# Both LSTM recurrences: the new cell and its tanh are kept in PSUM, the cell is written a second time to SBUF

## The chip, the cores and the metric

One core of one Trainium2 chip. The metric is the device time of one execution in microseconds: 794.75 us before, the median of 3 runs (794.42 to 795.66).

## The reference, cut to what matters

A batch of 8 images and 8 texts becomes 192 tokens of 64 features each. Image patches go through a small attention, text ids through a hashed embedding. A layer norm follows, then a sequence model of three LSTMs with 128 hidden units: one forward and one backward over the 192 tokens, whose last states together form a latent, and a decoder that gets this latent as its input in each of 192 steps. After a projection, a residual and a second layer norm, an MLP with token selection gives the output. The LSTM step, with z = x W + b + h U:

```
i, f, g, o = split(z, 4)
c = sigmoid(f) * c + sigmoid(i) * tanh(g)
h = sigmoid(o) * tanh(c)
```

Each step of a recurrence needs the h of the step before it, so its 192 steps are serial. Forward and backward don't need each other.

## The kernel before, in words

**Layout.** Hidden units lie on the 128 partitions, the batch of 8 in the columns, so that a state is a tile of 128x8. A sigmoid is written as (tanh(z/2) + 1)/2, so that ScalarE uses tanh alone, and factors of 2 are moved into weights and scales; the cell is kept doubled.

**Stages.** Up to about 123 us the tokens are made. The encoder then runs both directions side by side (d = 0 forward, d = 1 backward), in chunks of 16 rounds: chunk 0 written out, the others in loops. The decoder runs one recurrence (d = 0), again in chunks of 16 steps; beside chunk k it does the MLP of chunk k - 1, one small piece per step (`mlp(u, k)`). Selection and the store end the kernel.

**One step of direction d**, and who does it:

- PE (`recur`): z gets h times U. h is split into a half-precision part `ha` and a rest `hb`; 8 matmuls need `ha` alone (the high ones), 4 need `hb` (the low ones, behind a wait for `hb`). The last of the first three low ones releases the gates g, f, i, the fourth the gate o. The inputs of the next step (`inputs`, or `seed` in the decoder) are put into the same PSUM bank as soon as the gates are read.
- ScalarE (`step`): tanh of g, f, i from PSUM into `G` (L873), tanh of o (L876), then, once the new cell is there, its tanh into `tc` (L878).
- VectorE: `products` (L1118) multiplies (f, i) with (c, g) in one instruction, since `G` holds the cell beside the gate g; `cell` (L1124) adds the two halves, and the result goes into the other parity's slot of `G`; `scaled_o` (L1130) makes `osc` from the gate o; `state_high` (L1137, L1138) multiplies `osc` with `tc` twice, once into `ha` in half precision, once in full (into `H`, in the decoder into `hist`); `state_low` (L1143) subtracts: `hb`.

**Order.** Each engine runs its instructions in the order in which they are written, and semaphores join the engines. Each producer counts its own semaphore up by one a step, and the readers wait for a count. Of two waits ahead of one instruction, one is carried by the instruction; the second is a queue instruction of its own, which the profile shows at the line of that wait (L1136 for the wait on `osc` ahead of `ha`). In the encoder VectorE takes the directions in turn: `state_high` of one, `products` of the other, `state_low` of the one, `cell` and `scaled_o` of the other.

**PSUM.** Eight banks. The gates of d = 0 are in `zA` and `zB`, those of d = 1 in `p_a` and `p_small`. `p_x0` and `p_x1` serve the image and text stages; in the decoder the MLP uses `p_x1` for its second product (L719 to L721) and `p_x0` for a transpose (L725), which ScalarE copies out (L908). During the encoder both lie idle.

Of the kernel before, what the change touches and what calls it, by code (L numbers as in the profile page):

```python
# [23 lines left out]
ALU = mybir.AluOpType  # L24
ACT = mybir.ActivationFunctionType
AX = mybir.AxisListType

B, D, W = 8, 64, 64
# [9 lines left out]
CC = CH_T * B  # L38
# [46 lines left out]
def build(nc, x, ids, table, hashw, packa, packb, out):  # L85
    with ExitStack() as ctx:
        def sb(name, shape, dt=F32):
            return ctx.enter_context(nc.sbuf_tensor(name, shape, dt))

        def psum(name):  # L90
            return ctx.enter_context(nc.psum_tensor(name, [128, 512], F32))

        def sem(name):
            return ctx.enter_context(nc.semaphore(name))
# [5 lines left out]
        def A(name, rows=128):  # L100
            return ca[0:rows, PA[name][0]:PA[name][1]]

        def Bc(name, rows=D):
            return cb[0:rows, PB[name][0]:PB[name][1]]
# [55 lines left out]
        G = [sb(f"G{d}", [128, 2, 5, B]) for d in range(2)]  # L160
        prod = [sb(f"prod{d}", [128, 2, B]) for d in range(2)]
        osc = [sb(f"osc{d}", [128, B]) for d in range(2)]
        tc = [sb(f"tc{d}", [128, B]) for d in range(2)]
        H = [sb(f"H{d}", [128, B]) for d in range(2)]
        ha = [sb(f"ha{d}", [128, B], F16) for d in range(2)]
        hb = [sb(f"hb{d}", [128, B], F16) for d in range(2)]
# [15 lines left out]
        parts = sb("parts", [128, CC])  # L182
        ab = sb("ab", [128, CHUNKS * 128])
# [9 lines left out]
        zA, zB, p_small, p_a, p_b, p_x0, p_x1, p_t = [psum(n) for n in (  # L193
            "zA", "zB", "p_small", "p_a", "p_b", "p_x0", "p_x1", "p_t")]
        p_x = [p_x0, p_x1]
# [3 lines left out]
        s_x = [sem("s_x0"), sem("s_x1")]  # L199
        xt_copied = [sem("xt_copied0"), sem("xt_copied1")]  # L200
        L = {n: [sem(f"s_{n}{d}") for d in range(2)] for n in (
            "zgfi zo gates ogate prod cell osc tanhc ha hfull hb".split())}
        S = {n: sem("s_" + n) for n in (
            "xr qsum qp_mm qp qm qk_mm qk score_mm score negmax exp rsum xt_mm pt_mm pt y_mm yrow yt_mm y c_mm cmask ctxv ctxb "
            "o_mm h1 wq cen sq var root bc_mm xs xk_img x_img xk_txt xc_txt x_txt hash hidx gath txt tt_mm tt_copy weights memset "
# [24 lines left out]
        tcols = h1T[:, T_IMG * B:TOK].rearrange("d (t b) -> d b t", b=B)  # L230


        z_bank = (zA, p_a)
        o_bank = (zB, p_small)

# [218 lines left out]
        def _(pe):  # L454
            def mm(o, l, r, start=True, stop=True):
                return pe.matmul(o, l, r, start=start, stop=stop, skip_group_check=True)  # L456
# [240 lines left out]
            def mlp(u, k):  # L697

                if u == 1:
                    mm(p_t[0:D, 0:CC], A("Wo"), hist[:, :]).then_inc(S["f_mm"], 1)  # L700
                elif u == 2:
                    pe.wait_ge(S["h2"], k + 1)
                    mm(p_small[:, 0:CC], Bc("center"), h2[:, :]).then_inc(S["fcen"], 1)
                elif u == 3:
                    pe.wait_ge(S["fsq"], k + 1)
                    mm(p_a[:, 0:1], sq[:, :], Bc("mean")[:, 0:1]).then_inc(S["fvar"], 1)
                elif u == 6:

                    pe.wait_ge(S["newton"], 12 * k + 12)
                    mm(p_a[:, CC:2 * CC], rstd[:, :].broadcast_to([128, 128]), A("ident")).then_inc(S["fbc"], 1)  # L710
                elif u in (7, 8):
                    h = u - 7
                    pe.wait_ge(S["xn"], k + 1)
                    mm(p_b[:, h * 128:h * 128 + 128], Bc("w1", 65)[:, h * 128:h * 128 + 128], xn[:, :]).then_inc(S["u_mm"], 1)
                elif u == 9:
                    mm(p_a[:, 256:256 + CC], Bc("wr", 65), xn[:, :]).then_inc(S["r_mm"], 1)
                elif u == 11:
                    pe.wait_ge(S["ug"], k + 1)
                    mm(p_x1[:, 0:CC], A("w2a"), ug[:, 0:128], stop=False)  # L719
                elif u == 12:  # L720
                    mm(p_x1[:, 0:CC], A("w2b"), ug[:, 128:256], start=False).then_inc(S["y2_mm"], 1)  # L721
                elif u == 13:
                    pe.wait_ge(S["bt"], k + 1)
                    pe.wait_ge(S["at"], k + 1)
                    pe.transpose(p_x0[:, 0:CC], parts[:, :], A("ident")).then_inc(S["ab_mm"], 1)  # L725

            def dec_body(k, behind, extra={}):
                for u in range(CH_T):
# [39 lines left out]
        def _(act):  # L768
# [102 lines left out]
            def step(d, t, par):  # L871
                act.wait_ge(L["zgfi"][d], t + 1)
                act.activation(G[d][:, par, 1:4, :], z_bank[d][:, 0:3 * B].rearrange("p (g b) -> p g b", g=3), ACT.Tanh,  # L873
                               scale=Z_ACT).then_inc(L["gates"][d], 1)
                act.wait_ge(L["zo"][d], t + 1)
                act.activation(G[d][:, par, 4, :], o_bank[d][:, 0:B], ACT.Tanh, scale=Z_ACT).then_inc(L["ogate"][d], 1)  # L876
                act.wait_ge(L["cell"][d], t + 1)
                act.activation(tc[d][:, :], G[d][:, 1 - par, 0, :], ACT.Tanh, scale=0.5).then_inc(L["tanhc"][d], 1)  # L878

            def enc_body(c, extra=None):  # L880
                for u in range(CH_T):
# [9 lines left out]
            def mlp(u, k):  # L891

                if u == 1:
                    act.wait_ge(S["fcen"], k + 1)
                    act.activation(sq[:, :], p_small[0:D, 0:CC], ACT.Square).then_inc(S["fsq"], 1)
                    act.copy(cen[:, :], p_small[0:D, 0:CC]).then_inc(S["cenc"], 1)
                elif u == 7:
                    act.wait_ge(S["u_mm"], 2 * k + 2)
                    act.activation(usq[:, :], p_b[:, 0:256], ACT.Square).then_inc(S["usq"], 1)
                elif u == 8:  # L900
                    act.wait_ge(S["r_mm"], k + 1)
                    act.copy(wrow[:, bass.ds(k * CC, CC)], p_a[:, 256:256 + CC]).then_inc(S["wrow"], 1)
                elif u == 9:
                    act.wait_ge(S["uin2"], k + 1)
                    act.activation(uth[:, :], uin2[:, :], ACT.Tanh, scale=GELU_S).then_inc(S["uth"], 1)
                elif u == 12:
                    act.wait_ge(S["ab_mm"], k + 1)
                    act.copy(ab[:, bass.ds(k * 128, 128)], p_x0[:, 0:CC]).then_inc(S["ab"], 1)  # L908

            def dec_body(k, behind):  # L910
                for u in range(CH_T):
# [14 lines left out]
        def _(v):  # L926
# [185 lines left out]
                    image_low(2, EARLY, IMG_CHUNKS)  # L1112


            def products(d, t, par):

                v.wait_ge(L["gates"][d], t + 2)
                v.scalar_tensor_tensor(prod[d][:, :, :], G[d][:, par, 2:4, :], 1.0, G[d][:, par, 0:2, :], ALU.add,  # L1118
                                       ALU.mult).then_inc(L["prod"][d], 1)

            def cell(d, t, par):

                v.wait_ge(L["prod"][d], t + 1)
                v.scalar_tensor_tensor(G[d][:, 1 - par, 0, :], prod[d][:, 0, :], 0.5, prod[d][:, 1, :], ALU.mult,  # L1124
                                       ALU.add).then_inc(L["cell"][d], 1)

            def scaled_o(d, t, par):

                v.wait_ge(L["ogate"][d], t + 2)
                v.tensor_scalar(osc[d][:, :], G[d][:, par, 4, :], 1.0, 0.5 * H_SCALE, ALU.add,  # L1130
                                ALU.mult).then_inc(L["osc"][d], 1)

            def state_high(d, t, h_out):

                v.wait_ge(L["tanhc"][d], t + 1)
                v.wait_ge(L["osc"][d], t + 1)  # L1136
                v.tensor_tensor(ha[d][:, :], osc[d][:, :], tc[d][:, :], ALU.mult).then_inc(L["ha"][d], 1)  # L1137
                v.tensor_tensor(h_out, osc[d][:, :], tc[d][:, :], ALU.mult).then_inc(L["hfull"][d], 1)  # L1138

            def state_low(d, t, h_out):  # L1140

                v.wait_ge(L["hfull"][d], t + 1)
                v.tensor_tensor(hb[d][:, :], h_out, ha[d][:, :], ALU.subtract).then_inc(L["hb"][d], 1)  # L1143

            def enc_body(c, ahead, extra=None):

                for u in range(CH_T):
                    t, par = c * CH_T + u, u % 2
                    state_high(0, t, H[0][:, :])
                    products(1, t, par)  # L1150
                    state_low(0, t, H[0][:, :])
                    cell(1, t, par)
                    scaled_o(1, t, par)
                    if extra is not None:
                        extra(u)
                    state_high(1, t, H[1][:, :])
                    if ahead or u < CH_T - 1:
                        products(0, c * CH_T + (u + 1), 1 - par)
                    state_low(1, t, H[1][:, :])
                    if ahead or u < CH_T - 1:  # L1160
                        cell(0, c * CH_T + (u + 1), 1 - par)
                        scaled_o(0, c * CH_T + (u + 1), 1 - par)

            products(0, 0, 0)
            cell(0, 0, 0)
            scaled_o(0, 0, 0)
            enc_body(0, True, last_chunk)
# [213 lines left out]
```

## Time and profile before

| | us |
|---|---|
| median of 3 runs | 794.75 (794.42 to 795.66) |
| the profiled execution | 793.97 |
| its span in the profile | 792.2 |
| PE busy | 635.1 (80%) |
| VectorE (DVE) busy | 530.7 (67%) |
| ScalarE (ACT) busy | 355.3 (45%) |
| GpSimd (POOL) busy | 107.8 (14%) |

The span runs from the first to the last instruction of the core; the execution's own time is 1.8 us longer. Busy time is the sum over an engine's instructions and says little here: the matmuls are short and their ends are modelled, and engines that wait for each other in turn are each busy for a part of the step. PE's granted clock is 0.50 (1.2 GHz) throughout both recurrences. What is to be read is who waits for whom, and for how long, within one step.

### The profile page before, as it was taken

To read this page: it belongs to the slowest core of one execution; us is meant where nothing else is said; L and a number is where in the kernel's file an instruction comes from. 1 tells how busy PE (TensorE), PEld (TensorE's weight loads), DVE (VectorE), ACT (ScalarE), POOL (GpSimd) and SP (SyncE) were. 2 spreads that over 40 slices of the span, in tenths; PEclk is the share of its full clock that TensorE was granted. 3 is DMA by queue.
4 is the path that set the end of the run, shared out by engine and by line. 5 is a ranking of instruction groups with operands and counts; after the bars stand their busy time and mean duration, and the time that the engine had idled before them with its cause. 6 is when DMAs were issued, how large, how long until landed. Compare 5 with 4: busy or idle time off the path is not lost.

```text
span 792.2 us, 32768 instructions
## 1 busy us (share of the span) xinstructions
PE 635.1 (80%) x11908; PEld 548.0 (69%) x11908; DVE 530.7 (67%) x3787; ACT 355.3 (45%) x1986; POOL 107.8 (14%) x275
## 2 busy tenths in 40 slices
PE   4989947899999999999999757677767766777763
PEld 3777736799999999999998645555555555555552
DVE  3677687777777777777777656556656665665564
ACT  3876643455555555555555423333333333333330
POOL 7789230000000000000000001101110111011101
PEclk9999975555555555555555555555555555555555
DMA  8431000000000000000000000000000000000000
GB/s 327 131 115 53 0 1 3 3 4 2 0 0 0 0 0 0 0 0 0 0 0 2 3 2 1 1 0 0 0 0 0 0 0 0 0 0 0 1 1 21
DMA packets 7143, 13.28 MB, mean 17 GB/s; under 512 B 2429, under 2 KB 2429, under 8 KB 6974
## 3 DMA queue, kind: packets, MB, share of 16 engines
q1 hardware_dynamic: 5534, 12.00, 4.5%
q0 software_dynamic: 768, 0.53, 0.3%
q8 instruction: 26, 0.43, 0.2%
q10 hardware_dynamic: 800, 0.20, 0.1%
q14 instruction: 15, 0.12, 0.1%
HBM read 12.33 MB, written 0.39 MB: 16 GB/s over the span
## 4 chain that ended last, share of the span: by engine, by line
issue 81%; PE 8%; POOL 4%; DVE 4%; DMA 1%; POOLq 1%; ACT 1%; SPq 0%; DVEq 0%; ACTq 0%
PE p_b L456 2%; PE zA L456 2%; POOL rt L444 2%; PE zB L456 1%; DMA ca<-packa 1%; POOL ru L444 1%; PE p_x L467 1%; POOL rstd L444 1%; DVE ctxb L973 1%; DVE cmask L965 1%; DVE ctxv L970 1%; POOLq L443 1%; DVE beats L1247 0%; PE p_a L467 0%; PE p_t L509 0%
## 5 line engine op out<-in xcount | busy, mean ns | idle before, releaser
L878 ACT ACTIVATE tc<-G 128x8 f32<-128x8 f32 x576 | 120.1, 209 | 218.2 <-DVE G L1124 218.2
L1137 DVE TENSOR_TENSOR ha<-osc,tc 128x8 f16<-128x8 f32 x576 | 96.3, 167 | 111.4 <-ACT tc L878 111.0
L456 PE MATMUL zA<-ha,Ua 128*128 128x8 f16 x1152 | 113.2, 174 | 55.6 <-DVE ha L1137 49.1
L1118 DVE SCALAR_TENSOR_TENSOR prod<-G 128x16 f32<-128x16 f32 x576 | 100.7, 175 | 77.7 <-ACT G L873 75.6
L456 PEld LDWEIGHTS zA<-ha,Ua 128*128 128x128 f16 x1152 | 80.9, 104 | 91.0 <-DVE ha L1137 83.0
L873 ACT ACTIVATE G<-zA 128x24 f32<-128x24 f32 x384 | 72.9, 190 | 135.8 <-PE zA L456 133.4
L456 PE MATMUL zA<-ha,Ul 128*128 128x8 f16 x1152 | 105.7, 168 | 0.0
L1124 DVE SCALAR_TENSOR_TENSOR G<-prod 128x8 f32<-128x8 f32 x576 | 96.2, 167 | 6.6
L1130 DVE TENSOR_SCALAR osc<-G 128x8 f32<-128x8 f32 x576 | 94.4, 164 | 0.0
L456 PE MATMUL zA<-hb,Ua 128*128 128x8 f16 x1152 | 92.7, 175 | 0.5
L444 POOL TENSOR_TENSOR rt<-rstd 128x1 f32<-128x1 f32 x36 | 6.9, 193 | 631.2 <-DVE rstd L1199 629.3
L456 PEld LDWEIGHTS zA<-ha,Ul 128*128 128x128 f16 x1152 | 85.4, 108 | 0.0
L456 PE MATMUL zA<-zcs,ident 128*128 128x24 f16 x384 | 44.4, 192 | 49.6 <-ACT G L873 48.8
L456 PE MATMUL zA<-XK,WK 128*128 (+1 forms) x576 | 67.0, 173 | 7.7 <-DVE XK L1073 7.7
L456 PEld LDWEIGHTS zA<-zcs,ident 128*128 128x128 f16 x384 | 25.6, 112 | 65.8 <-ACT G L873 64.9
L456 PE MATMUL p_a<-XK,WK 128*128 (+1 forms) x576 | 66.8, 173 | 0.0
L876 ACT ACTIVATE G<-zB 128x8 f32<-128x8 f32 x384 | 66.1, 172 | 0.0
L1143 DVE TENSOR_TENSOR hb<-H,ha 128x8 f16<-128x8 f32 x396 | 65.2, 165 | 0.5
L456 PE MATMUL zB<-hb,Ua 128*128 128x8 f16 x384 | 64.5, 168 | 0.0
L456 PE MATMUL zB<-ha,Ua 128*128 128x8 f16 x384 | 64.5, 168 | 0.0
L456 PE MATMUL zB<-ha,Ul 128*128 128x8 f16 x384 | 64.4, 168 | 0.0
L1138 DVE TENSOR_TENSOR H<-osc,tc 128x8 f32<-128x8 f32 x396 | 63.0, 159 | 0.0
(253 smaller groups left out, 1983.6 us busy)
## 6 DMA issues: line engine op xcount, KB each, us to landing
X<-x SPq DMA_DIRECT2D x8, 1024.0 KB, 5.7
ca<-packa SPq DMA_DIRECT2D x1, 2514.5 KB, 15.8
ca<-packa SPq DMA_DIRECT2D x1, 649.0 KB, 7.6
emb<-table,hidx POOLq DMA_INDIRECT x16, 3.2
out<-fin SPq DMA_DIRECT2D x2, 96.0 KB, 1.8
out<-fin ACTq DMA_DIRECT2D x2, 96.0 KB, 1.9
cb<-packb SPq DMA_DIRECT2D x1, 163.0 KB
hwt<-hashw,widx POOLq DMA_INDIRECT x8, 3.0
```

The costliest lines, as they stand in the source:

```text
L443: pool.wait_ge(S["newton"], k * 12 + (4 * r + m))
L444: pool.tensor_tensor(o[:, :], a[:, :], b[:, :], op).then_inc(S["newton"], 1)
L456: return pe.matmul(o, l, r, start=start, stop=stop, skip_group_check=True)
L873: act.activation(G[d][:, par, 1:4, :], z_bank[d][:, 0:3 * B].rearrange("p (g b) -> p g b", g=3), ACT.Tanh, scale=Z_ACT).then_inc(L["gates" ...
L876: act.activation(G[d][:, par, 4, :], o_bank[d][:, 0:B], ACT.Tanh, scale=Z_ACT).then_inc(L["ogate"][d], 1)
L878: act.activation(tc[d][:, :], G[d][:, 1 - par, 0, :], ACT.Tanh, scale=0.5).then_inc(L["tanhc"][d], 1)
L1118: v.scalar_tensor_tensor(prod[d][:, :, :], G[d][:, par, 2:4, :], 1.0, G[d][:, par, 0:2, :], ALU.add, ALU.mult).then_inc(L["prod"][d], 1)
L1124: v.scalar_tensor_tensor(G[d][:, 1 - par, 0, :], prod[d][:, 0, :], 0.5, prod[d][:, 1, :], ALU.mult, ALU.add).then_inc(L["cell"][d], 1)
L1130: v.tensor_scalar(osc[d][:, :], G[d][:, par, 4, :], 1.0, 0.5 * H_SCALE, ALU.add, ALU.mult).then_inc(L["osc"][d], 1)
L1137: v.tensor_tensor(ha[d][:, :], osc[d][:, :], tc[d][:, :], ALU.mult).then_inc(L["ha"][d], 1)
L1138: v.tensor_tensor(h_out, osc[d][:, :], tc[d][:, :], ALU.mult).then_inc(L["hfull"][d], 1)
L1143: v.tensor_tensor(hb[d][:, :], h_out, ha[d][:, :], ALU.subtract).then_inc(L["hb"][d], 1)
```

## The change

The tile `tc` in SBUF goes. Two slices of a PSUM bank per direction take the new cell and its tanh, `p_x0` for d = 0 and `p_x1` for d = 1. VectorE computes the cell twice: first into PSUM, which releases ScalarE's tanh (semaphore `cell`), then into `G` in SBUF as before (a new semaphore, `kept`). ScalarE's tanh reads PSUM and writes PSUM, and the two products of `state_high` read it there. `products` gets a second wait, on `kept` of the step before, except at the first step of each direction. Since `p_x0` is now in use during the decoder, the MLP's transpose and its copy move to other columns of `p_x1`.

```diff
-        tc = [sb(f"tc{d}", [128, B]) for d in range(2)]
...
+        tc = [p_x[d][:, B:2 * B] for d in range(2)]
+        new_cell = [p_x[d][:, 0:B] for d in range(2)]
...
-                    pe.transpose(p_x0[:, 0:CC], parts[:, :], A("ident")).then_inc(S["ab_mm"], 1)
+                    pe.transpose(p_x1[:, CC:2 * CC], parts[:, :], A("ident")).then_inc(S["ab_mm"], 1)
...
-                act.activation(tc[d][:, :], G[d][:, 1 - par, 0, :], ACT.Tanh, scale=0.5).then_inc(L["tanhc"][d], 1)
+                act.activation(tc[d], new_cell[d], ACT.Tanh, scale=0.5).then_inc(L["tanhc"][d], 1)
...
-                    act.copy(ab[:, bass.ds(k * 128, 128)], p_x0[:, 0:CC]).then_inc(S["ab"], 1)
+                    act.copy(ab[:, bass.ds(k * 128, 128)], p_x1[:, CC:2 * CC]).then_inc(S["ab"], 1)
...
-            def products(d, t, par):
+            def products(d, t, par, kept=True):
 
                 v.wait_ge(L["gates"][d], t + 2)
+                if kept:
+                    v.wait_ge(L["kept"][d], t)
...
                 v.wait_ge(L["prod"][d], t + 1)
+                v.scalar_tensor_tensor(new_cell[d], prod[d][:, 0, :], 0.5, prod[d][:, 1, :], ALU.mult,
+                                       ALU.add).then_inc(L["cell"][d], 1)
                 v.scalar_tensor_tensor(G[d][:, 1 - par, 0, :], prod[d][:, 0, :], 0.5, prod[d][:, 1, :], ALU.mult,
-                                       ALU.add).then_inc(L["cell"][d], 1)
+                                       ALU.add).then_inc(L["kept"][d], 1)
...
-                v.tensor_tensor(ha[d][:, :], osc[d][:, :], tc[d][:, :], ALU.mult).then_inc(L["ha"][d], 1)
-                v.tensor_tensor(h_out, osc[d][:, :], tc[d][:, :], ALU.mult).then_inc(L["hfull"][d], 1)
+                v.tensor_tensor(ha[d][:, :], osc[d][:, :], tc[d], ALU.mult).then_inc(L["ha"][d], 1)
+                v.tensor_tensor(h_out, osc[d][:, :], tc[d], ALU.mult).then_inc(L["hfull"][d], 1)
```

## Rows read from the trace of the kernel before

**Rows 1.** Instructions of line 1137: encoder window, decoder window; durations, first and last start

```profile
L1137 DVE TENSOR_TENSOR ha<-osc,tc x384: 148/167/169, 123.1 to 448.6; 128x8 f16<-128x8 f32 x192
...
L1137 DVE TENSOR_TENSOR ha<-osc,tc x192: 166/167/169, 452.3 to 769.1; 128x8 f16<-128x8 f32 x192
```

**Rows 2.** Waits of the whole span: us in total, times, longest us

```profile
ACT tc L878 <- DVE G L1124: 218.2, 576, 1.0
...
DVE ha L1137 <- ACT tc L878: 111.0, 569, 0.5
```

**Rows 3.** Timeline of a decoder step: start us, us, instruction [idle before <-releaser]

```profile
657.28 0.18 DVE L1118 SCALAR_TENSOR_TENSOR prod<-G 128x16 f32<-128x16 f32 x1 [0.17 <-ACT G L873]
...
657.49 0.17 DVE L1124 SCALAR_TENSOR_TENSOR G<-prod 128x8 f32<-128x8 f32 x1
657.58 0.16 DVE L1130 TENSOR_SCALAR osc<-G 128x8 f32<-128x8 f32 x1
657.69 0.21 ACT L878 ACTIVATE tc<-G 128x8 f32<-128x8 f32 x1 [0.38 <-DVE G L1124]
657.93 0.17 DVE L1137 TENSOR_TENSOR ha<-osc,tc 128x8 f16<-128x8 f32 x1 [0.19 <-ACT tc L878]
658.01 0.16 DVE L1138 TENSOR_TENSOR hist<-osc,tc 128x8 f32<-128x8 f32 x1
...
658.15 0.19 PE L456 MATMUL zA<-ha,Ua 128*128 128x8 f16 x1 [0.23 <-DVE ha L1137]
...
658.21 0.17 DVE L1143 TENSOR_TENSOR hb<-hist,ha 128x8 f16<-128x8 f32 x1
...
658.43 0.24 PE L456 MATMUL zA<-hb,Ua 128*128 128x8 f16 x3
...
658.93 0.17 DVE L1118 SCALAR_TENSOR_TENSOR prod<-G 128x16 f32<-128x16 f32 x1 [0.56 <-ACT G L873]
```

**Rows 4.** Timeline within an encoder round

```profile
400.63 0.17 DVE L1124 SCALAR_TENSOR_TENSOR G<-prod 128x8 f32<-128x8 f32 x1
...
401.08 0.17 DVE L1137 TENSOR_TENSOR ha<-osc,tc 128x8 f16<-128x8 f32 x1 [0.20 <-ACT tc L878]
...
401.23 0.17 PE L456 MATMUL zB<-XC,WC 128*128 x1
401.24 0.18 DVE L1118 SCALAR_TENSOR_TENSOR prod<-G 128x16 f32<-128x16 f32 x1
...
401.30 0.19 PE L456 MATMUL zA<-ha,Ua 128*128 128x8 f16 x1
```

**Rows 5.** Groups of ScalarE by shape: xcount | busy us, mean ns | idle before

```profile
L878 ACT ACTIVATE tc<-G 128x8 f32<-128x8 f32 x576 | 120.1, 209 | 218.2 <-DVE G L1124 218.2
...
L876 ACT ACTIVATE G<-p_small 128x8 f32<-128x8 f32 x192 | 33.0, 172 | 0.0
```

**Rows 6.** Groups of VectorE by shape

```profile
L1130 DVE TENSOR_SCALAR osc<-G 128x8 f32<-128x8 f32 x576 | 94.4, 164 | 0.0
...
L1204 DVE TENSOR_TENSOR xn<-p_a,cen 64x128 f32<-64x128 f32 x12 | 3.4, 282 | 4.1 <-PE p_a L456 4.1
L1207 DVE TENSOR_TENSOR parts<-h,xn 64x128 f32<-64x128 f32 x12 | 3.3, 277 | 0.0
...
L1196 DVE TENSOR_SCALAR ru<-var 128x1 int32<-128x1 int32 x12 | 1.8, 153 | 0.0
L1193 DVE TENSOR_SCALAR var<-p_a 128x1 f32<-128x1 f32 x12 | 1.8, 152 | 1.8 <-PE p_a L456 1.8
```

**Rows 7.** Line 1136 in two windows: 657.77 to 657.80, 342.45 to 342.48

```profile
L1136 DVEq EVENT_SEMAPHORE  x1: 21/21/21, 657.8 to 657.8; - x1
...
L1136 DVEq EVENT_SEMAPHORE  x1: 21/21/21, 342.5 to 342.5; - x1
```

**Rows 8.** Timeline at the start of an encoder iteration

```profile
342.17 0.21 ACT L878 ACTIVATE tc<-G 128x8 f32<-128x8 f32 x1 [0.37 <-DVE G L1124]
...
342.52 0.17 DVE L1137 TENSOR_TENSOR ha<-osc,tc 128x8 f16<-128x8 f32 x1 [0.30 <-ACT tc L878]
```

More of the change, by code:

```diff
@@ L201, in build @@
         L = {n: [sem(f"s_{n}{d}") for d in range(2)] for n in (
-            "zgfi zo gates ogate prod cell osc tanhc ha hfull hb".split())}
+            "zgfi zo gates ogate prod cell kept osc tanhc ha hfull hb".split())}
         S = {n: sem("s_" + n) for n in (
@@ L1149, in enc_body @@
                     state_high(0, t, H[0][:, :])
-                    products(1, t, par)
+                    products(1, t, par, extra is None or u > 0)
                     state_low(0, t, H[0][:, :])
@@ L1162, in enc_body @@
                         scaled_o(0, c * CH_T + (u + 1), 1 - par)
-            products(0, 0, 0)
+            products(0, 0, 0, False)
             cell(0, 0, 0)
```

## The prediction, written before the changed kernel was run

> **What bounds the kernel now.** I read the line rows first, for where the steps lie: two stretches of 192 rounds each, the encoder (two recurrences, d = 0 and 1, 384 `ha` products from 123.1 to 448.6 us) and the decoder (one recurrence, 192 products, 452.3 to 769.1) [rows 1]. Together they are 640 of the 792.2 us span, and they are all that the change touches except one PSUM bank of the MLP. Then the waits: ScalarE waits for the cell before each of its 576 tanh (218.2 us), VectorE for that tanh before nearly every `ha` product (569 of 576, 111.0 us) [rows 2]. That says latency, not load.
>
> Then the timeline of one decoder step [rows 3]. The chain is: products at 657.28, cell at 657.49, tanh 657.69 to 657.90, `ha` at 657.93, H (here into `hist`) at 658.01, `hb` at 658.21, the three low matmuls at 658.43, and after ScalarE's gates the next products at 658.93: 1.65 us. The high matmuls, which need `ha` alone, begin at 658.15; the low ones begin 0.05 after `hb` ends, so `ha`, H and `hb` all lie on the path. `osc` (657.58 to 657.74) lies beside it: it is over 0.19 before `ha` starts.
>
> In the encoder [rows 4] each recurrence has the same chain (cell at 400.63, `ha` at 401.08) and the two alternate, half a round apart, so both run at their own latency. VectorE and PE have little air there: the next recurrence's products start 0.16 behind `ha`, and PE's last input matmul (401.23) is 0.07 ahead of the next high matmul (401.30).
>
> **What the change does to one step.** Four things, each 192 times in the decoder and 192 times (one per round and recurrence, both in parallel) in the encoder: 384 serial steps, so 1 ns in a step is 0.38 us.
>
> The tanh reads PSUM. ScalarE's 8-column tanh takes 209 ns from SBUF (`tc`) and 172 from PSUM (`p_small`) [rows 5]: -37 ns. Its write also goes to PSUM; no row shows ScalarE or VectorE writing there. For ScalarE's write I bound it by the same 37 ns on either side and take 0, because the next paragraphs take it off the path.
>
> The `ha` and H products read PSUM. VectorE's one-column operation takes 152 ns from PSUM (`var`) and 153 from SBUF (`ru`); a product of 64x128 takes 282 with one PSUM operand (`xn`) and 277 with none (`parts`) [rows 6]. So a row moves by -1 to +5 ns; both lie on the path (H starts a fixed 0.08 ahead of the end of `ha`), so -2 to +10 a step. I take 0, by the rows nearest in size. The Trainium skill (VectorE: DVE Perf Modes, The TRN2 errata) has a VectorE operation that reads PSUM at 62 cycles more than one that reads SBUF; the `var` and `ru` rows do not show it. By that figure, an estimate, the two products would add 0.13 us a step and the kernel would end near 842 us.
>
> The cell is written twice, first to PSUM, then to SBUF, and `osc` stands behind both. VectorE's neighbours that wait for nothing start 0.08 to 0.09 apart (cell to `osc`, `ha` to H [rows 3]; I take 0.084, a row of 167 ns less the 0.083 by which rows overlap). So the second write puts `osc` 0.084 later. Is that hidden? The `ha` product has two waits; the tanh wait rides on the instruction, the one on `osc` is a separate instruction of VectorE's queue, L1136, of 21 ns. In the step shown it lies between 657.77 and 657.80, some 0.04 behind the end of `osc` [rows 3, 7]. What follows it on the queue must still be issued. At the start of an encoder iteration, where the tanh had ended at 342.38, that wait lies at 342.45 to 342.48 and `ha` starts at 342.52: 0.044 behind it [rows 7, 8]. Hence two ways to `ha`, both from the start of the cell:
> - now: 0.441 (657.49 to 657.93; hundredths, the like in the encoder), through the tanh;
> - new, through the tanh: cell 0.167, hand-over 0.033, tanh 0.172, hand-over 0.033 = 0.405, plus whatever the cell's PSUM write costs more;
> - new, through `osc`: 0.084 + 0.084 + `osc` 0.164 [rows 6] + 0.038 + 0.021 + 0.044 = 0.435.
>
> The later one counts: 0.435. The tanh gives up 37 ns and the step keeps 6. So what is late next is `osc`, and 30 ns of the shorter tanh (and all of a quicker or slower PSUM write up to that) is cover.
>
> The cell's PSUM write. Unknown; VectorE's reads from PSUM are its nearest rows (-1 to +5 ns), the farthest is ScalarE's 37 ns between the two memories. Through the tanh it costs nothing until 30 ns; it counts in full only if it also delays the second write's start. I take 0 and keep 37 for the range.
>
> The products' added wait, on `kept`. It comes second, so by the pattern of L1136 it is a 21 ns instruction of VectorE's queue ahead of the products, satisfied about a round before. In the decoder VectorE idles 0.56 ahead of the products [rows 3]: nothing. In the encoder it stands between H and the other recurrence's products; what is queued behind it is those products, then `hb` and the cell. Issue of the wait and of what follows takes some 0.02 + 0.044 from `ha`'s start on, against 0.16 that are there [rows 4]: nothing, at most 0.02 where a register is computed ahead of it.
>
> The MLP's transpose moves from one PSUM bank to another with the same instructions, once in 16 steps: nothing.
>
> **Sum.** 384 x -6 ns = -2.3 us. The profiled execution took 793.97 us (792.2 span and 1.8 around it), 0.8 below the median of the runs, 794.75; from the median: 792.4.
>
> **Rivals.**
> - *The whole tanh gain arrives* (`osc` is not late: the issue behind its wait costs much less in mid-stream than at a loop's start). For it: 0.044 was seen only right behind a branch. Against: the wait itself, 0.06 behind `osc`, can't shrink, so `osc` gives at least 0.391 and the tanh's 0.405 decides: -36 x 384 = -13.8 us, 781. PE's 0.07 of air in each half round of the encoder leaves room for it.
> - *The PSUM write holds VectorE*: the cell's write there is slower by what another memory costs ScalarE, 37 ns, and the second write starts that much later. Then `osc` gives 0.472, +31 x 384 = +11.9 us, 806.6. It turns slower from 6 ns of such delay on. For it: no row has VectorE write PSUM. Against: VectorE's rows do not care from which memory they read.
> - *The PSUM reads cost* the 5 ns of the `xn` row each: +10 - 6 = +4 a step, +1.5 us, 796.3. For it: a two-operand product, as here; against: 128 columns there, 8 here. The quoted rule of the skill is this rival at thirteen times the price.
> - *Nothing moves*: the issue behind the wait is 0.05, not 0.044, or `osc` starts 0.09 apart twice. Then 0.44 stands against 0.44: 794.8. All rows are of hundredths, so I cannot exclude it.
>
> **How the numbers follow.** My forecast 0.42 (792.4, own range 790.5 to 794), the whole gain or a part beyond 3 ns more 0.16, the held VectorE 0.15, dear reads 0.11 (0.03 of it at the rule's price), nothing moves 0.16. What a measurement of this kernel can tell from no change is 0.2%, 1.6 us. Faster: three quarters of the forecast and the whole gain, 0.47. Same: the rest of the forecast's lower side, nothing moves: 0.25. Slower: held VectorE, dear reads, 0.28 with a little of the forecast's tail. The range leaves out the upper end of the held VectorE and the far end of the whole gain: 784 to 805.
>
> **What would show it.** Tanh row near 172 ns or less and its reader, `ha`, no longer started by the tanh but some 0.10 behind the end of `osc`; the wait of L1136 ending just ahead of `ha`; cell to `ha` 0.43 to 0.44, two cell rows 0.08 apart, the round still near 1.65 us. The cell's row length decides the held-VectorE rival, the `ha` and H rows the dear reads. I am wrong if `ha` follows the tanh at 0.03 in most steps: then the gain is near 14 us, or, if the cell row has grown beyond 0.2, the loss is its growth.

## The result and the profile after

The changed kernel takes 825.27 us (824.54 to 825.59), against 794.59 us of the kernel before beside it (794.16 to 795.66): ratio 1.040 [1.036, 1.044], slower by 30.7 us. The prediction was 792.4 and its range ended at 805. The profiled execution took 824.54 us, its span is 822.7. Executions of most of the kernels below, and of the one before, differ by some 6 us (before, beside e1: 787.4 to 795.3), in the traces by a shorter stage ahead of the encoder (first `ha` at 117 us in e10, 121 in e3 and e5, near 123 in the others), so that each ratio goes against executions of the kernel before made beside it.

Where the time lies is seen first in the line rows of `ha`, encoder window and decoder window (the counterpart of [rows 1]):

```profile
L1142 DVE TENSOR_TENSOR ha<-osc,p_x x384: 158/163/165, 122.9 to 481.3; 128x8 f16<-128x8 f32 x192
...
L1142 DVE TENSOR_TENSOR ha<-osc,p_x x192: 161/161/164, 485.0 to 799.7; 128x8 f16<-128x8 f32 x192
```

From the first to the last `ha` the encoder went from 325.5 to 358.4 us (+32.9), the decoder from 316.8 to 314.7 (-2.1). The decoder gained somewhat more than was forecast (192 steps of 6 ns are 1.2 us); the encoder lost all of it and far more. The waits of VectorE (us in total, times, longest) have a row with a releaser that this line did not have in the kernel before (the counterpart of [rows 2]):

```profile
DVE ha L1142 <- issue: 24.7, 9, 3.0
...
DVE prod L1121 <- issue: 3.7, 11, 0.4
DVE H L1143 <- issue: 2.3, 10, 0.2
```

"issue" is time in which the engine waited for nothing that the profile shows. Nine times, up to 3.0 us each: 24.7 us, and 6.0 more in small pieces. The nine are the nine branches back of VectorE's encoder loop. The timeline of the first one, VectorE alone (compare [rows 8]):

```profile
181.94 0.17 DVE L1135 TENSOR_SCALAR osc<-G 128x8 f32<-128x8 f32 x1
184.82 0.16 DVE L1142 TENSOR_TENSOR ha<-osc,p_x 128x8 f16<-128x8 f32 x1 [2.73 <-issue]
184.91 0.15 DVE L1143 TENSOR_TENSOR H<-osc,p_x 128x8 f32<-128x8 f32 x1
```

and the loop line's own queue instructions from 181 to 186 us:

```profile
L1173 DVEq COMPARE_BRANCH  x1: 56/56/56, 181.9 to 181.9; - x1
L1173 DVEq FUSED_REGOPS  x1: 62/62/62, 184.6 to 184.6; - x1
```

The branch is taken at 181.9, and the next thing that VectorE's queue does at all, a register operation, comes at 184.6. The data for `ha` had long been there: the tanh of this step ran from 181.98 to 182.14. In the kernel before, at the start of an iteration, `ha` came 0.46 behind the start of `osc` (342.52 in [rows 8]):

```profile
342.06 0.17 DVE L1130 TENSOR_SCALAR osc<-G 128x8 f32<-128x8 f32 x1
```

What moves in those 2.7 us is shown by the DMA view of 181.9 to 184.8 (40 slices, then the queue: packets, MB, share), and of the whole encoder loop, 150 to 460 us:

```profile
GB/s 0 0 0 0 0 0 0 0 0 0 0 0 0 113 0 0 0 0 0 0 0 0 0 0 0 0 0 0 0 0 0 0 0 0 0 0 0 0 0 0
...
q14 instruction: 1, 0.01, 0.9%
...
q14 instruction: 49, 0.40, 0.4%
```

One packet of instructions starts 1.0 us after the branch and takes 0.42 (0.9% of 16 engines' 2.9 us); over the loop the queue moved 49 of them, near 5 an iteration. The kernel before moved 6 in that stretch, none of them between 180 and 420 us.

A step of the decoder (the counterpart of [rows 3]), with the separate wait on `osc` ahead of `ha`:

```profile
680.72 0.17 DVE L1127 SCALAR_TENSOR_TENSOR p_x<-prod 128x8 f32<-128x8 f32 x1
680.80 0.16 DVE L1129 SCALAR_TENSOR_TENSOR G<-prod 128x8 f32<-128x8 f32 x1
680.88 0.17 DVE L1135 TENSOR_SCALAR osc<-G 128x8 f32<-128x8 f32 x1
680.92 0.16 ACT L879 ACTIVATE p_x<-p_x 128x8 f32<-128x8 f32 x1 [0.38 <-DVE p_x L1127]
681.14 0.16 DVE L1142 TENSOR_TENSOR ha<-osc,p_x 128x8 f16<-128x8 f32 x1
681.23 0.16 DVE L1143 TENSOR_TENSOR hist<-osc,p_x 128x8 f32<-128x8 f32 x1
...
L1141 DVEq EVENT_SEMAPHORE  x1: 21/21/21, 681.1 to 681.1; - x1
```

`ha` is no longer started by the tanh, which ended 0.06 ahead, at 681.08 (680.92 and 162 ns); it follows the end of `osc` (681.05) by 0.09 to 0.10. The groups by shape (the counterpart of [rows 5, 6]):

```profile
L879 ACT ACTIVATE p_x<-p_x 128x8 f32<-128x8 f32 x576 | 93.3, 162 | 260.5 <-DVE p_x L1127 260.5
L1127 DVE SCALAR_TENSOR_TENSOR p_x<-prod 128x8 f32<-128x8 f32 x576 | 100.6, 175 | 6.6
L1129 DVE SCALAR_TENSOR_TENSOR G<-prod 128x8 f32<-128x8 f32 x576 | 92.2, 160 | 0.5
L1143 DVE TENSOR_TENSOR H<-osc,p_x 128x8 f32<-128x8 f32 x396 | 61.7, 156 | 2.3 <-issue 2.3
```

The tanh is shorter than forecast (162 ns; it was 209), the cell's PSUM write costs 8 ns (175; it was 167), and the products that read PSUM are a little shorter, not longer (`ha` 161 to 163, was 167; H 156, was 159).

### The profile page after: what moved, and what is told of

The parts are those of the page before. It is cut to its first block, busy times and chain, and to the rows that moved or that the text cites. A ratio compares the mean times of both kernels' runs of the same rounds, so it can differ in the third digit from the quotient of the medians.

```text
span 822.7 us, 33918 instructions
## 1 busy us (share of the span) xinstructions
PE 639.0 (78%) x11908; PEld 547.9 (67%) x11908; DVE 583.1 (71%) x4363; ACT 333.9 (41%) x1986; POOL 108.1 (13%) x275
## 4 chain that ended last, share of the span: by engine, by line
issue 82%; PE 8%; POOL 4%; DVE 4%; DMA 1%; POOLq 1%; ACT 1%; SPq 0%; DVEq 0%; ACTq 0%
PE p_b L457 2%; PE zA L457 2%; POOL rt L445 2%; PE zB L457 1%; DMA ca<-packa 1%; POOL ru L445 1%; DVE ctxb L974 1%; PE p_x L468 1%; POOL rstd L445 1%; DVE cmask L966 1%; DVE ctxv L971 1%; POOLq L444 1%; DVE beats L1252 0%; PE p_a L468 0%; PE p_t L510 0%
## 5 line engine op out<-in xcount | busy, mean ns | idle before, releaser
L879 ACT ACTIVATE p_x<-p_x 128x8 f32<-128x8 f32 x576 | 93.3, 162 | 260.5 <-DVE p_x L1127 260.5
L1142 DVE TENSOR_TENSOR ha<-osc,p_x 128x8 f16<-128x8 f32 x576 | 93.5, 162 | 83.8 <-issue 24.7
L1127 DVE SCALAR_TENSOR_TENSOR p_x<-prod 128x8 f32<-128x8 f32 x576 | 100.6, 175 | 6.6
L1129 DVE SCALAR_TENSOR_TENSOR G<-prod 128x8 f32<-128x8 f32 x576 | 92.2, 160 | 0.5
```

Of the source, the lines that this page charges most:

```text
L879: act.activation(tc[d], new_cell[d], ACT.Tanh, scale=0.5).then_inc(L["tanhc"][d], 1)
L1127: v.scalar_tensor_tensor(new_cell[d], prod[d][:, 0, :], 0.5, prod[d][:, 1, :], ALU.mult, ALU.add).then_inc(L["cell"][d], 1)
L1142: v.tensor_tensor(ha[d][:, :], osc[d][:, :], tc[d], ALU.mult).then_inc(L["ha"][d], 1)
```

## The experiments

Two lengths are used below, both worked out from the starts of `ha` in a trace: the decoder step (median distance between neighbours) and the encoder round (median distance within d = 0). Before: 1.654 and 1.656 us; after: 1.634 and 1.665. Single executions are compared by these lengths and by the stretches from the first to the last `ha`.

**What makes the loop stall?** VectorE's queue runs 244 instructions per encoder iteration before and 308 after (counted in the traces): two more per recurrence and round, the second cell and the wait on `kept`, in 2 recurrences and 16 rounds. Theory A: the queue's instructions are fetched in fixed pieces, and the loop stalls when, from the place where it happens to lie, it touches more pieces than are held. Theory B: 308 are too many wherever they lie. Theory C: the stall belongs to the changed instructions themselves. The trace hints at the piece: besides the stall at the branch there are small ones (0.1 to 0.4 us) behind the loop's instructions 33, 161 and 289, 128 apart, and a packet has 0.51 MB / 62 = 8 KB, which would be 64 bytes for each of 128 instructions. If these are the edges of pieces, the loop lies as 33 + 128 + 128 + 19: in four of them.

**e1_moved40.** Forty tiny writes of VectorE to an unused tile at the start of the changed kernel; the loop then lies 40 instructions later, as 121 + 128 + 59.

```diff
+            for i in range(40):
+                v.memset(spare[:, i:i + 1], 0.0)
             v.wait_ge(s_ca, 16)
```

> The changed kernel, with 40 tiny VectorE memsets ahead of everything else, where VectorE waits for its first data anyway: VectorE's program is the same, but its encoder loop (308 instructions an iteration, 244 before the change) lies 40 places later. Theory A (the loop no longer fits the blocks of instructions that VectorE holds, counted from block edges, so the branch back waits for code): moved by 40 it touches one block fewer, the 2.7 us behind each of the 9 branches back go, and with them the smaller stalls in mid-loop; about 792 us. Theory B (308 is too many wherever it lies): 825 us. Theory C (the stall comes from the PSUM cell or the new wait at the top of the loop): 825 us.

Measured: 792.03 us, ratio 0.998 [0.994, 1.002]. The stall is gone; over the loop the queue moved 6 packets:

```profile
q14 instruction: 6, 0.05, 0.1%
```

So 40 instructions of extra work, placed early, take 33 us off. This kernel is the change without the stall: round 1.667, step 1.634. In sum it is worth nothing: the profiled execution took 794.30 us, the kernel before 794.32 in the median (the lower median of e1 has more of the shorter executions in it).

**e2_short_loop.** The changed kernel with 8 rounds instead of 16 per iteration of VectorE's encoder loop, and twice the iterations.

```diff
-            with v.Fori(1, CHUNKS - 1) as c:
-                enc_body(c, True)
+            with v.Fori(2, 2 * (CHUNKS - 1)) as c:
+                enc_body(c, True, None, CH_T // 2)
```

> The changed kernel, VectorE's encoder loop runs 20 iterations of 8 rounds instead of 10 of 16; the other engines' loops are as they were. Theories A and B: 154 instructions always fit, no 2.7 us stall; some 0.3 us for each of the branches, 10 more of them: 794 to 797 us. Theory C: a stall at each of 19 branches, 850 us.

Measured: 796.45 us, ratio 1.003 [1.000, 1.006]; 156 instructions in two pieces, no stall, 10 more branches. It says that the loop is the place; it does not part A from B.

**e3_before_filled** and **e4_before_filled_moved63.** The kernel before, with two tiny writes per recurrence and round that nobody reads, so that its loop too has 308 instructions. e3 leaves it where it lay, 64 places ahead of the changed kernel's loop (97 + 128 + 83; the 63 of the expectation is one short); e4 adds 63 such writes at the very start, so that it lies one place ahead of the changed kernel's.

```diff
+            def fill(d, on):
+                for i in range(2 if on else 0):
+                    v.memset(pad[:, 2 * d + i:2 * d + i + 1], 0.0)
...
                     scaled_o(1, t, par)
+                    fill(1, on)
```

> The kernel before (no PSUM cell, no new wait), with 64 tiny memsets added to each iteration of VectorE's encoder loop, where VectorE waits for the tanh: 308 instructions an iteration as after the change. Its place in the program is 63 earlier than in the changed kernel, so that by theory A it still fits: no stall, 794 to 797 us. Theory B: 2.7 us or more at each branch back, 820 to 828 us. Theory C: 794 to 797 us.

> The same as the run before this, with 63 more memsets at the very start, so that the loop lies where that of the changed kernel lies. Theories A and B: the stalls are there without any of the change, 820 to 828 us. Theory C: 794 to 797 us.

Measured: e3 792.26, e4 822.86 us, one execution each. The waits of VectorE in e4 have the row of the changed kernel, though nothing of the change is in it:

```profile
DVE ha L1141 <- ACT tc L880: 106.7, 560, 0.5
...
DVE ha L1141 <- issue: 25.8, 9, 3.1
```

B falls with e3 (308 instructions, no stall), C with e4 (stall, no change). e1, which has all of the change and 308 instructions without a stall, had spoken against both.

**e5_moved128, e10_moved104, e11_moved116.** e1 with 128, 104 and 116 writes. If a piece is 128 long, a move by 128 changes nothing and the stall must stay (A2); if it were two blocks of 256, as theory A1 had it, the stall should go. With the edges as read above, 104 gives 57 + 128 + 123, three pieces; 116 gives 45 + 128 + 128 + 7, four.

> The changed kernel, moved by 128 memsets at the start instead of 40. In the profile of the changed kernel the small stalls inside an iteration lie 128 instructions apart, so code comes in pieces of 128. Theory A1 (VectorE holds two blocks of 256 instructions): moved by 128 the loop touches two blocks instead of three, no stall, 791 to 794 us. Theory A2 (it holds three pieces of 128 and no more): a move by 128 changes nothing, the loop still touches four pieces, 822 to 826 us.

> The changed kernel moved by 104. If VectorE's code comes in pieces of 128 and only three can be held, the loop of 308, which begins 33 places ahead of a piece's edge in the changed kernel, touches three pieces for moves from 33 to 109 and four outside of that. Moved by 104: three, no stall, 791 to 794 us.

> The same moved by 116, twelve further: the end of the loop reaches a fourth piece by seven instructions. Pieces of 128, three held: stalls of 2.7 us at nine branches, 820 to 826 us. If only the distance from the loop's start to an edge counts: 791 to 794 us.

Measured: e5 822.09 (stall), e10 787.53 in a run with the shorter beginning (no stall; first to last encoder `ha` 328.5 us, after 358.4, e1 327.6), e11 823.59 (stall), one execution each. The waits in e11:

```profile
DVE ha L1145 <- issue: 29.3, 9, 3.4
```

Seven instructions over an edge cost 29 us (first to last encoder `ha` 357.9 in e11, 328.5 in e10). A1 is wrong, A2 holds in every kernel that ran (the edges are read off the stalls of the changed kernel, and the other kernels' places are counted from there):

| kernel | instructions per iteration | lies as | stall |
|---|---|---|---|
| before, e9 | 244 | 97+128+19 | no |
| after | 308 | 33+128+128+19 | 24.7 us |
| e1, e6 | 308 | 121+128+59 | no |
| e2 | 156 | 33+123 | no |
| e3 | 308 | 97+128+83 | no |
| e4 | 308 | 34+128+128+18 | 25.8 us |
| e5 | 308 | 33+128+128+19 | 25.1 us |
| e7 | 276 | 24+128+124 | no |
| e8 | 276 | 64+128+84 | no |
| e10 | 308 | 57+128+123 | no |
| e11 | 308 | 45+128+128+7 | 29.3 us |

The Trainium skill (Runtime: NRT & Kernel Launch, Instruction fetch mechanics) has the mechanism: a taken branch to a target outside of the window held must wait for a fetch. Its sizes, two blocks of 256 instructions, are A1's; for this queue e5 contradicts them.

**Where did the step's gain go?** e1 leaves the second question: step -20 ns, round +11, in sum nothing. Theories: `osc`, put later by the second cell, sets `ha`, and the added wait on `kept` sets the encoder's next products.

**e6_kept_behind_osc.** e1, with the second cell written behind `osc`.

```diff
-                v.scalar_tensor_tensor(G[d][:, 1 - par, 0, :], prod[d][:, 0, :], 0.5, prod[d][:, 1, :], ALU.mult,
-                                       ALU.add).then_inc(L["kept"][d], 1)
...
             def scaled_o(d, t, par):
...
                                 ALU.mult).then_inc(L["osc"][d], 1)
+                v.scalar_tensor_tensor(G[d][:, 1 - par, 0, :], prod[d][:, 0, :], 0.5, prod[d][:, 1, :], ALU.mult,
+                                       ALU.add).then_inc(L["kept"][d], 1)
```

> The changed kernel moved by 40 (no code stalls), with the cell's second write (SBUF) put behind osc instead of ahead of it. If osc and the wait on it are what ends last before ha (cell to ha 430 ns there), ha now follows the tanh: 175 + 33 + 162 + 33 = 403 ns, 27 less a step in the decoder and, if nothing else stands in the way, in the encoder: 781 to 783 us. Rival, the second write itself holds VectorE or the tanh sets ha already: 791 to 793 us.

Measured: 782.25 us, ratio 0.987 [0.982, 0.991]; step 1.608 (-26 ns against e1), round 1.626 (-41). A step:

```profile
640.25 0.17 DVE L1130 SCALAR_TENSOR_TENSOR p_x<-prod 128x8 f32<-128x8 f32 x1
640.34 0.16 DVE L1136 TENSOR_SCALAR osc<-G 128x8 f32<-128x8 f32 x1
640.41 0.16 DVE L1138 SCALAR_TENSOR_TENSOR G<-prod 128x8 f32<-128x8 f32 x1
640.46 0.16 ACT L880 ACTIVATE p_x<-p_x 128x8 f32<-128x8 f32 x1 [0.38 <-DVE p_x L1130]
640.66 0.16 DVE L1145 TENSOR_TENSOR ha<-osc,p_x 128x8 f16<-128x8 f32 x1
```

Cell to `ha` is 0.41 in this step, 402 ns in the median; in the changed kernel it is 0.42 (680.72 to 681.14), 429 ns in the median. `ha` stands 0.04 behind the tanh's end (640.62): the tanh decides again.

**e7_no_added_wait.** e1 without the wait on `kept` and without its semaphore; VectorE runs in order, so the products still come behind the write.

```diff
                 v.wait_ge(L["gates"][d], t + 2)
-                if kept:
-                    v.wait_ge(L["kept"][d], t)
```

> The changed kernel moved by 40, without the wait on kept ahead of the products and without its semaphore: the order of VectorE's own instructions keeps the cell's second write ahead of its reader, since a wait of hb on H lies between them. If the queue instruction of that wait is what holds the products 23 ns after each second handover in the encoder, the round falls from 1.667 to 1.645 us: 4 us less than with the wait, about 788 us; the decoder stays at 1.634 a step. Rival, the round is set by the chain through PE: no change, 792 us.

Measured: 786.87 us, ratio 0.992 [0.988, 0.995]; the median step stays (1.633), the round falls by 34 ns to 1.633, more than the 23 expected. The turn from d = 1 to d = 0, first of the changed kernel, with its added wait's row in the window of 420.2 to 420.6 us, then of e7, then of the kernel before:

```profile
420.27 0.16 DVE L1142 TENSOR_TENSOR ha<-osc,p_x 128x8 f16<-128x8 f32 x1
...
420.36 0.15 DVE L1143 TENSOR_TENSOR H<-osc,p_x 128x8 f32<-128x8 f32 x1
...
420.49 0.17 DVE L1121 SCALAR_TENSOR_TENSOR prod<-G 128x16 f32<-128x16 f32 x1
...
L1120 DVEq EVENT_SEMAPHORE  x1: 21/21/21, 420.4 to 420.4; - x1
```

```profile
400.51 0.16 DVE L1143 TENSOR_TENSOR ha<-osc,p_x 128x8 f16<-128x8 f32 x1
...
400.59 0.16 DVE L1144 TENSOR_TENSOR H<-osc,p_x 128x8 f32<-128x8 f32 x1
400.69 0.17 DVE L1122 SCALAR_TENSOR_TENSOR prod<-G 128x16 f32<-128x16 f32 x1
```

```profile
401.89 0.17 DVE L1137 TENSOR_TENSOR ha<-osc,tc 128x8 f16<-128x8 f32 x1 [0.19 <-ACT tc L878]
...
402.08 0.17 DVE L1118 SCALAR_TENSOR_TENSOR prod<-G 128x16 f32<-128x16 f32 x1
```

The products start 0.22 behind `ha` with the wait, 0.18 without it and 0.19 in the kernel before. The 0.16 of [rows 4] belongs to the other turn, from d = 0 to d = 1; there the wait adds nothing (median 173 ns in e1, 175 in e7).

The decoder, too, pays for the wait, at the step that holds a branch back, which the median step does not show. In e1 the products there come 1.08 behind `ha`, with 0.64 of idle time, in place of 1.00 and 0.56:

```profile
584.79 0.16 DVE L1145 TENSOR_TENSOR ha<-osc,p_x 128x8 f16<-128x8 f32 x1
...
585.87 0.18 DVE L1124 SCALAR_TENSOR_TENSOR prod<-G 128x16 f32<-128x16 f32 x1 [0.64 <-ACT G L875]
```

All seven kernels with the wait have such steps, 85 to 90 ns longer than the median one, ten of them; the six without it (before, e3, e4, e7, e8, e9) have no such group.

**e8_both.** The changed kernel with the edits of e6 and e7 and no writes at the start; 31 waits fewer ahead of the loop put it into three pieces.

> Both edits of the two runs before in the changed kernel, and no memsets ahead: an iteration has 276 instructions and lies some 30 places earlier than in the changed kernel, so that by theory A it touches two blocks and no stall is seen; by theory B (276 is still too many) 9 stalls of 2.7 us and more. Theory A: decoder step 1.607, encoder round 1.62 to 1.64, 776 to 781 us. Theory B: 805 us or more.

Measured: 779.81 us, ratio 0.983 [0.979, 0.987]; step 1.608, round 1.625. The two edits overlap in the encoder: either alone gives 1.626 to 1.633, both 1.625.

**e9_tanh_alone.** The kernel before, with only the tanh moved to PSUM (and the MLP's transpose, as in the change): no second cell, no added wait, 244 instructions.

```diff
-                act.activation(tc[d][:, :], G[d][:, 1 - par, 0, :], ACT.Tanh, scale=0.5).then_inc(L["tanhc"][d], 1)
+                act.activation(tc[d], G[d][:, 1 - par, 0, :], ACT.Tanh, scale=0.5).then_inc(L["tanhc"][d], 1)
...
-                v.tensor_tensor(ha[d][:, :], osc[d][:, :], tc[d][:, :], ALU.mult).then_inc(L["ha"][d], 1)
+                v.tensor_tensor(ha[d][:, :], osc[d][:, :], tc[d], ALU.mult).then_inc(L["ha"][d], 1)
```

> One part of the change alone: the tanh goes to PSUM, the cell is written once, to SBUF, as before; no added instruction and no added wait. If ScalarE's write to PSUM saves the 10 ns between its 162 (PSUM to PSUM) and 172 (PSUM to SBUF) rows, and VectorE's two products save the 5 and 4 ns of their rows, each of them on the path, a step falls from 1.654 to 1.635 us and the kernel by up to 384 times 19 ns = 7 us: 785 to 788 us against 792 to 794. Rival, the saving needs the cell in PSUM too: 792 to 794 us.

Measured: 781.33 us, ratio 0.982 [0.978, 0.986], better than expected (785 to 788); step 1.618, round 1.624. Its groups:

```profile
L879 ACT ACTIVATE p_x<-G 128x8 f32<-128x8 f32 x576 | 103.8, 180 | 218.7 <-DVE G L1125 218.7
...
L1138 DVE TENSOR_TENSOR ha<-osc,p_x 128x8 f16<-128x8 f32 x576 | 93.3, 162 | 95.6 <-ACT p_x L879 95.1 <-DVE rcol L1051 0.3
L1139 DVE TENSOR_TENSOR H<-osc,p_x 128x8 f32<-128x8 f32 x396 | 61.0, 154 | 0.0
```

The destination alone is worth 29 of the 47 ns by which the tanh's instruction became shorter (209 to 180, then 162), with `osc` still covered: `ha` waits for the tanh 569 times, as before [rows 2]. Moving the source as well gives the other 18, and that is what the second cell, its wait and 64 instructions per iteration were paid for. e8 and e9 are both quicker than the kernel before, clear of noise; their intervals can't tell them apart, and e9 is the smaller edit.

## Why the prediction was wrong

**The step that failed is the sum's cover of the added instructions.** It priced the second cell and the wait on `kept` by what they do within one step: 0.084 that puts `osc` later, and a 21 ns instruction behind cover. That they are also 64 more instructions in a loop that is fetched anew when it touches a fourth piece was no term, and none of the rivals. The start of an iteration was looked at for its issue alone [rows 8]; the loop's instructions were not counted. From the kernel before only the rise from 244 to 308 could have been known: the edges of the pieces are read off the stalls. The account of the encoder: nine branches 24.7 us and the small stalls 3.7 + 2.3, by the rows of the waits (0.5 of these lies in the decoder), and 192 rounds of 9 ns more, 1.7: together some 32 of the 32.9 that it lost. e1 agrees: without the stalls its encoder is 30.8 us shorter than that of the changed kernel.

**What decides `ha`: right.** The later of two ways, through `osc` and its separate wait, forecast at 0.435 from the cell; it is 0.43 (medians of the trace: the separate wait, L1141, begins 38 ns behind the end of `osc` and takes 21, and `ha` starts 45 behind it, as forecast), and e6 shows it by taking `osc` out of the way (tanh way forecast 0.405, then 0.402). The rival that the whole tanh gain arrives fell with that.

**PSUM reads: mis-sized.** Taken at 0 within -2 to +10 ns a step. `ha` and H got 5 and 3 ns shorter, with H starting 4 ns sooner behind `ha`, so that `hb` starts 8 ns sooner behind `ha`. The median decoder step fell by 20 ns, not 6: 12 from the cell to `ha` (441 to 429, where 6 was forecast, since `osc` starts 77 ns, not 84, behind the second write) and 8 behind `ha`. The rule quoted from the Trainium skill, by which such reads cost 62 cycles more, is not seen here: 162 against 167 ns.

**The tanh's write to PSUM: mis-sized, at no cost here.** Taken at 0, it is -29 ns from an SBUF source (e9 against before) and -10 from a PSUM source (162 against the 172 of gate o [rows 5]). Since `osc` decided, the change could not use it.

**The cell's write to PSUM: mis-sized, at no cost here.** Taken at 0, it is +8 ns, within the bound of 37 and within the cover that `osc` gives. The second write still starts 0.084 later, so the rival of a held VectorE did not come about.

**The added wait: taken as nothing in the decoder and at most 0.02 in the encoder; it is 34 ns a round** (e7 against e1). The room for it was read at one of the two turns alone, the 0.16 of [rows 4]. At the other a register operation of 40 ns (L1118) stands ahead of the wait, and the products come 0.06 behind the end of ScalarE's gates where they come 0.03 behind it without the wait (medians of e1 and e7). 192 x 34 ns = 6.5 us; from the first to the last `ha` e7's encoder is 5.2 us shorter than e1's (322.4 for 327.6). In the decoder the ten steps that hold a branch back cost 0.9 us together. e7's decoder is 2.1 us shorter than e1's (312.9 for 315.0); the rest of that is in steps whose place shifts when the loop is moved, and its cause is not shown.

**Without the stall it would still have been no gain.** e1 against before: the decoder is 1.7 us shorter (315.0 for 316.8), the encoder 2.1 longer (327.6 for 325.5), where 1.2 less was forecast for each. That is the outcome of the rival *nothing moves*, by other means: what the shorter step gave in the decoder, the added wait took in the encoder (e7's round, without it, is 23 ns below that of the kernel before). That e1's median, 792.03, lies beside the forecast of 792.4 is luck.

## What to carry to other kernels

Before adding an instruction to a loop body of some hundred instructions, count the engine's queue instructions per iteration, second waits included, and look for "issue" idle right behind the branch and for a growing instruction queue: a loop that crosses one piece too many lost 2.7 us and more at every branch back here, whatever the added instructions did (e4). To tell such a stall from the edit's own cost, move the loop with idle instructions ahead of it. And before a value is doubled to serve two memories, try the half that needs no second write: here it gave nearly all.

## What the runs showed of the hardware

- VectorE's instructions come in pieces of 128 (packets of 8 KB; stalls 128 apart; a move by 128 changes nothing). A loop in two or three pieces runs without a fetch (in those kernels the queue moves no packet between 182 and 420 us), one in four stalls at each branch back, 2.7 to 3.4 us, with near 5 packets an iteration. In the gap looked at, the packet starts 1.0 us behind the branch and has landed at 1.4; what the rest, to 2.7, is spent on is open, and so is how many pieces are held (shown is only that three do and four don't). That this queue is VectorE's is inferred: it grew with VectorE's stalls in the changed kernel, e4, e5 and e11 (49 packets each in the encoder loop) and in none of the kernels without (5 to 7).
- ScalarE's tanh of 128x8 takes 209 ns from SBUF to SBUF, 172 from PSUM to SBUF (gate o), 180 from SBUF to PSUM, 162 from PSUM to PSUM. The Trainium skill (ScalarE: Activation LUTs, Step-by-step: what each stage is for) says that PSUM is the quicker destination for ScalarE; the runs agree and give the sizes, 29 and 10 ns.
- VectorE's product `ha` takes 162 ns with one operand in PSUM and 167 with both in SBUF, H 156 and 159; the cell's write to PSUM takes 175, to SBUF 160 (as second write) to 167.
